# Scores placed by stage, row sums moved to GpSimd, and the last layer's finishing cut into five steps

### What is the reference?

```python
# attention layer (second of three; the first takes entity embeddings as values)
Wh = h @ W
e = leaky_relu((Wh @ a1)[:, None] + (Wh @ a2)[None, :])
scores = where(adj > 0, e, NEG_INF)
h_prime = softmax(scores, axis=1) @ Wh
x = layernorm(x + elu(h_prime))
...
# last layer
a = adj_mat.astype(x.dtype)
agg = einsum('ji,jd->id', a, x)
x = layernorm(x + relu(agg @ U.T / a.sum(axis=0)[:, None]))
```

### What was edited?

`by_relu` gets rules by stage: in the first layer 28 of 64 tiles go to VectorE in stages two to seven (24 before) and 48 in the eighth (24 before); in layers two and three 23 of 64 in the first seven stages (24 before), at other places within the stage; the eighth stages of layers two and three are as before. For layers two and three GpSimd adds the 64 blocks of features into one tile as they come, and one matmul of 64 columns takes the place of eight of 512. In the last layer `finish_columns` has five steps in place of two, each put behind one conversion of a block.

```diff
@@ -40,7 +40,9 @@
 HIGH_BITS = -4096
 ACT_BLOCKS = (0, 3, 6)
 DVE_BLOCKS = (1, 2, 4, 5, 7)
+COLUMN_STEPS = ((3, 0), (3, 3), (4, 0), (4, 3), (6, 1))
 NORM_BOUND = 8.25
+MAX_TILES = (2, 5, 7, 10, 13, 15, 19, 21, 24, 26, 31, 34, 37, 40, 43, 46, 49, 52, 55, 58, 60, 61, 63)
 
 
 def build(nc, x, adj, ent, W0, a0, W1, a1, W2, a2, UT, out):
@@ -69,6 +71,16 @@
             return True
         if L == LAYERS - 1 and s == NS - 1:
             return u < 2
+        if L == 0 and s == NS - 1:
+            return u % 4 == 0
+        if L == 0 and u >= TS // 2:
+            return u % 2 == 0
+        if L > 0 and s == 0 and SB <= u < 5 * SB:
+            return u % 4 != 2
+        if L > 0 and s == 0 and u >= 5 * SB:
+            return u % 2 == 0
+        if L > 0 and 0 < s < NS - 1:
+            return u not in MAX_TILES
         return u % 8 not in (2, 5, 7)
 
     relus_to, maxes_to = [], []
@@ -103,7 +115,7 @@
     S1_AT0, R2_AT0 = (58, 59), (60, 61)
     S1_AT, R2_AT = (59, 60), (61, 62)
     LATE_R2_AT = (49, 51)
-    HSUM_FROM = 38
+    HSUM_AT = 40
     EMPTY_AT, EMPTY_AT_FIRST = (44, 45), (59, 60)
     COLUMNS_AT = 31
     LAST_TROW_AT = {33: 0, 35: 1, 36: 2}
@@ -133,7 +145,7 @@
                 if two_part(S):
                     if L > 0 and u in LAST_TROW_AT:
                         count_fill(("trow", L, NS - 1, LAST_TROW_AT[u]))
-                    if L > 0 and u == HSUM_FROM + SB - 1:
+                    if L > 0 and u == HSUM_AT:
                         count_fill(("hsum", L))
                     if u == late_parts_at(S):
                         count_fill(("parts", version(S)))
@@ -461,8 +476,24 @@
                 blocks = slice(SB * c, SB * c + SB)
                 pool.wait_ge(pv_done, KT * L - TS + SB * (c + 1))
                 pool.wait_ge(x_done, NS * (L - 1) + c + 1)
-                pool.memset(x_aug[:, blocks, F - 1:F], 1.0)
+                pool.memset(x_aug[:, blocks, F - 1:F], 1.0).then_inc(aug_step, 1)
                 pool.tensor_copy(x_aug[:, blocks, 0:F - 1], x_cur[:, blocks, 0:F - 1]).then_inc(aug_done, 1)
+                pool.wait_ge(aug_step, NS * (L - 1) + c + 1)
+                pool.wait_ge(aug_done, NS * (L - 1) + c + 1)
+                if L > 1 and c == 0:
+                    pool.wait_ge(sums_split, L)
+                for b in range(SB):
+                    block = x_aug[:, SB * c + b, :]
+                    if c == 0 and b == 0:
+                        last = pool.tensor_copy(x_sum, block)
+                    else:
+                        last = pool.tensor_tensor(x_sum, x_sum, block, ALU.add)
+                    if b < SB - 1:
+                        then(last)
+                if c == NS - 1:
+                    last.then_inc(x_summed, 1)
+                else:
+                    then(last)
 
             pool.wait_ge(ent_in, 16)
             for g in range(SLOTS):
@@ -811,7 +842,11 @@
             def split_sums(L):
                 hs = e_o[:, 1, :]
                 dve.wait_ge(fill_done, fill_no[("hsum", L)] + 1)
-                dve.tensor_reduce(hs, misc.rearrange("p (b f) -> p f b", b=SB), AX_X, ALU.add).then_inc(fill_copied, 1)
+                if L == 0:
+                    last = dve.tensor_reduce(hs, misc.rearrange("p (b f) -> p f b", b=SB), AX_X, ALU.add)
+                else:
+                    last = dve.tensor_copy(hs, misc[:, 0:F])
+                last.then_inc(fill_copied, 1)
                 dve.wait_ge(fill_copied, fill_no[("hsum", L)] + 1)
                 then(split_parts(hs, [sum_parts[:, i, :] for i in range(PARTS)], e_o[:, 0, :]))
                 then(dve.tensor_scalar(sum_rows[:, :], sum_parts[:, 0, :], sum_at[:, 0:1], None, ALU.mult))
@@ -969,7 +1004,7 @@
                                 dve.wait_ge(st_done, S)
                                 split_t(L, slice(NB - SB, NB))
                                 columns(L, slice(NB - SB, NB)).then_inc(cols_done, 1)
-                            if u == HSUM_FROM + SB:
+                            if u == HSUM_AT + 2:
                                 split_sums(L)
                         if s == NS - 2 and L < LAYERS - 1 and u == COLUMNS_AT:
                             dve.wait_ge(st_done, S)
@@ -989,10 +1024,10 @@
             dve.sem_inc(parts_done, 1)
             S = NS * LAYERS
 
-            def from_bytes(g):
+            def from_bytes(g, blocks=DVE_BLOCKS):
                 at = 3 * CH + g
                 dve.wait_ge(chunk_in[slot_of[at]], 16 * fills_of[at])
-                for b in DVE_BLOCKS:
+                for b in blocks:
                     if g > 0:
                         dve.wait_ge(agg_step, SB * (g - 1) + b + 1)
                     dve.tensor_scalar(adj_f[:, b, :], chunk(at)[:, b, :], 0.0, None, ALU.is_le).then_inc(adj_done, 1)
@@ -1013,35 +1048,40 @@
 
             lin = [banks[:, 6 + i, 0:SB // 2 * FA].rearrange("p (b f) -> p b f", b=SB // 2) for i in range(2)]
 
-            def finish_columns(jc, k):
-                if k == 0:
+            def finish_columns(jc, i):
+                if i == 0:
                     dve.wait_ge(lin_ps_done, jc + 1)
                     dve.wait_ge(out_ready, jc)
-                    for i in range(2):
-                        part = slice(SB // 2 * i, SB // 2 * i + SB // 2)
-                        last = dve.reciprocal(e_small[:, 0, part], lin[i][:, :, F])
+                    for h in range(2):
+                        part = slice(SB // 2 * h, SB // 2 * h + SB // 2)
+                        last = dve.reciprocal(e_small[:, 0, part], lin[h][:, :, F])
                     then(last)
                     dve.tensor_scalar(e_small[:, 6, :], e_small[:, 0, :], 0.0, None, ALU.mult)
-                    for i in range(2):
-                        part = slice(SB // 2 * i, SB // 2 * i + SB // 2)
-                        last = dve.tensor_tensor(e_o[:, part, :], lin[i][:, :, 0:F],
+                if i == 1:
+                    for h in range(2):
+                        part = slice(SB // 2 * h, SB // 2 * h + SB // 2)
+                        last = dve.tensor_tensor(e_o[:, part, :], lin[h][:, :, 0:F],
                                                  e_small[:, 0, part].unsqueeze(2).to_broadcast([P, SB // 2, F]), ALU.mult)
                     then(last)
+                if i == 2:
                     dve.scalar_tensor_tensor(out=e_o[:, :, :], in0=e_o[:, :, :], scalar=0.0,
                                              in1=x_cur[:, SB * jc:SB * jc + SB, :], op0=ALU.max, op1=ALU.add)\
                        .then_inc(relu_done, 1)
+                if i == 3:
                     dve.wait_ge(relu_done, jc + 1)
                     dve.tensor_reduce(e_small[:, 1, :], e_o[:, :, :], AX_X, ALU.add).then_inc(sum_done, 1)
-                if k == 1:
+                if i == 4:
                     dve.wait_ge(sq_done, jc + 1)
                     dve.tensor_reduce(e_small[:, 3, :], e_x[:, :, :], AX_X, ALU.add).then_inc(var3_done, 1)
 
             for g in range(3, NS * NS):
-                from_bytes(g)
-                if g >= NS and g % NS in (1, 3):
-                    finish_columns(g // NS - 1, g % NS // 2)
-            for k in range(2):
-                finish_columns(NS - 1, k)
+                jc, r = g // NS, g % NS
+                for i in range(len(DVE_BLOCKS)):
+                    from_bytes(g, (DVE_BLOCKS[i],))
+                    if jc > 0 and (r, i) in COLUMN_STEPS:
+                        finish_columns(jc - 1, COLUMN_STEPS.index((r, i)))
+            for i in range(len(COLUMN_STEPS)):
+                finish_columns(NS - 1, i)
 
         @block.tensor
         def _(pe):
@@ -1235,14 +1275,10 @@
                         if two_part(S):
                             if L > 0 and u in LAST_TROW_AT:
                                 t_row_fill(L, NS - 1, LAST_TROW_AT[u])
-                            if L > 0 and HSUM_FROM <= u < HSUM_FROM + SB:
-                                i = u - HSUM_FROM
-                                if i == 0:
-                                    next_fill(("hsum", L))
-                                    pe.wait_ge(aug_done, NS * L)
-                                last = sum_features(i)
-                                if i == SB - 1:
-                                    last.then_inc(fill_done, 1)
+                            if L > 0 and u == HSUM_AT:
+                                next_fill(("hsum", L))
+                                pe.wait_ge(x_summed, L)
+                                pe.matmul(misc[:, 0:F], ones[:, :], x_sum, start=True, stop=True).then_inc(fill_done, 1)
                             if u == late_parts_at(S):
                                 parts_fill(version(S))
                             if L > 0 and u in LATE_R2_AT:
```

More of the change, by code:

```diff
@@ L248, in build @@
         x_aug = h_mem[:, :].rearrange("p (b f) -> p b f", f=F)
+        x_sum = wa_rows[:, 0, 0, :]
         acc_t = e_x[:, :, :].rearrange("p b f -> p (b f)")
@@ L344, in build @@
         aug_done = sem("aug_done")
```

(2 more changed lines are left out.)

### What did one profiled run look like?

The page is one execution under the profiler, slowest core; times in us unless marked ns, Lnnn a source line. Parts: engine busy times, 40 slices in busy tenths (PEclk is TensorE's granted clock), DMA queues, the critical chain, the costliest instruction groups (busy, mean ns, idle before and its releaser), DMA issues.

```text
span 3503.3 us, 86216 instructions
## 1 busy us (share of the span) xinstructions
PE 3293.2 (94%) x36868; PEld 1469.4 (42%) x36868; DVE 3078.4 (88%) x4890; ACT 3008.8 (86%) x3024; POOL 282.7 (8%) x286
## 2 busy tenths in 40 slices
PE   3899999999999999999999999989999999998997
PEld 2333333333333333344444443434444444445776
DVE  6988888888886889999999997999999999978887
ACT  1898888888888888999999999989999999987675
POOL 2001010010110000000000000000000000000332
PEclk8899999999999999999999999999999999999998
DMA  9998787887873111222222221112222222224662
GB/s 146 134 207 126 115 122 119 115 120 112 122 117 95 61 51 60 74 74 74 74 74 74 74 72 63 61 61 74 74 74 74 74 74 74 74 86 149 224 244 81
DMA packets 118080, 347.43 MB, mean 99 GB/s; under 512 B 15296, under 2 KB 84928, under 8 KB 84928
## 3 DMA queue, kind: packets, MB, share of 16 engines
q1 hardware_dynamic: 45984, 270.62, 21.1%
q0 software_dynamic: 67584, 67.12, 21.0%
q10 hardware_dynamic: 4128, 4.19, 0.6%
HBM read 474.02 MB, written 69.21 MB: 155 GB/s over the span
## 4 chain that ended last, share of the span: by engine, by line
PE 54%; ACT 19%; issue 16%; DVE 10%; POOL 0%; SPq 0%; DMA 0%; DVEq 0%; ACTq 0%; POOLq 0%
PE banks L1194 21%; ACT prob L602 13%; PE banks L1181 12%; PE banks L1293 7%; PE banks L1202 6%; PE banks L1169 4%; ACT banks L591 4%; DVE scrap L765 4%; DVE banks L841 3%; PE banks L1087 1%; ACT rows L514 1%; PE banks L1115 1%; PE banks L1156 1%; PE banks L1077 0%; PE banks L1142 0%
## 5 line engine op out<-in xcount | busy, mean ns | idle before, releaser
L765 DVE CUSTOM_DVE_ANT_0 scrap<-t_row,ring 128x1024 int8<-128x1024 f32 x1536 | 1814.9, 1221 | 8.6 <-ACT t_row L606 3.7
L1194 PE MATMUL banks<-prob,h_mem 128*64 128x512 f32 x6144 | 1622.5, 608 | 46.8 <-ACT prob L602 28.2
L602 ACT ACTIVATE prob<-banks,at_col 128x1024 f32<-128x1024 f32 x946 | 1051.1, 1112 | 176.6 <-PE banks L1181 170.9
L591 ACT ACTIVATE banks<-rows,tb_col 128x1024 f32<-128x1024 f32 x946 | 1056.8, 1117 | 11.3
L1181 PEld LDWEIGHTS banks<-big_diag,ring 128*64 128x64 fp8e4 x24576 | 764.1, 110 | 665.3 <-issue 418.4
L841 DVE SCALAR_TENSOR_TENSOR banks<-rows,nb_col 128x1024 f32<-128x1024 f32 x590 | 759.7, 1292 | 304.6 <-ACT prob L602 239.6
L1181 PE MATMUL banks<-big_diag,ring 128*64 128x128 bf16 x24576 | 973.1, 222 | 55.0 <-DVE banks L841 54.3
L602 ACT ACTIVATE prob<-banks,t_col 128x1024 f32<-128x1024 f32 x590 | 654.3, 1109 | 59.1 <-PE banks L1181 58.7
L1169 PEld LDWEIGHTS banks<-rows_sb,sel 3*128 3x128 bf16 x1892 | 88.8, 91 | 780.0 <-ACT banks L591 542.5
L1194 PEld LDWEIGHTS banks<-prob,h_mem 128*64 128x64 f32 x6144 | 307.6, 136 | 188.5 <-ACT prob L602 119.0
L1169 PE MATMUL banks<-rows_sb,sel 3*128 3x512 bf16 x1892 | 368.3, 386 | 5.2 <-ACT banks L591 4.2
(11 more groups left out here) (171 smaller groups left out, 945.0 us busy)
## 6 DMA issues: line engine op xcount, KB each, us to landing
ring<-mask_bytes SPq DMA_DIRECT2D x192, 1024.0 KB, 4.8
ring<-in_adj POOLq DMA_DIRECT2D x128, 512.0 KB, 12.4
mask_bytes<-ring SPq DMA_DIRECT2D x64, 1024.0 KB, 4.5
out_x<-x_cur SPq DMA_DIRECT2D x8, 256.0 KB, 3.8
prob<-in_L_gnn_a SPq DMA_DIRECT2D x6, 0.2 KB, 7.2
prob<-in_L_gnn_W SPq DMA_DIRECT2D x3, 16.0 KB, 7.2
h_mem<-in_L_gnn_entity_embs ACTq DMA_DIRECT2D x1, 0.2 KB, 13.4
x_cur<-in_x ACTq DMA_DIRECT2D x1, 0.2 KB, 24.2
```

The costliest lines, as they stand in the source:

```text
L591: act.activation(z(k), rows[:, S % 2, 0, :], ACT.Relu, bias=tb_col[:, lp, jb:jb + 1]).then_inc(relu_score, 1)
L602: act.activation(prob[:, k % PROBS, :], z(k), ACT.Exp, bias=shift[:, lp, jb:jb + 1]).then_inc(exp_done, 1)
L765: dve.tensor_tensor_reduce(scrap[:, no % 2, :], t_row[:, W * c:W * c + W], chunk(g)[:, b, :], 1.0, -3.0e38, ALU.subtract, ALU.max, part_ma ...
L1194: last = pe.matmul(banks[F * h:F * h + F, 6, :], x_aug[:, jb, :], prob[:, k % PROBS, BANK * h:BANK * h + BANK], start=fresh, stop=False, s ...
```

### How long did it take before?

| | |
|---|---|
| median of 3 runs | 3507.89 us (3507.72 to 3508.89) |
| profiled execution, its own time | 3505.11 us |
| its span | 3503.3 us |
| TensorE matmul busy | 3293.2 us (94%) |
| VectorE busy | 3078.4 us (88%) |
| ScalarE busy | 3008.8 us (86%) |
| GpSimd busy | 282.7 us (8%) |
| granted TensorE clock, mean | 0.984 |

### What was predicted before the run?

TensorE was taken to pace layer one's stages two to seven, VectorE its last; ScalarE and VectorE were equally busy in later middle stages. 9 - 3 + 4 + 7 + 14 = 31 us: 3507.9 to about 3477 us, range 3462 to 3498.

### Did it help?

Change in run time: -0.39%.

The changed kernel takes 3493.09 us (median of 6 runs, 3491.78 to 3495.74), the kernel before 3507.94 us beside it: ratio 0.9961, 95% interval 0.9951 to 0.9971, or 14.9 us.

What follows compares the result with a forecast made beforehand.

Steps and rivals of the forecast that it cites:

- Last layer, forecast 14 us: Last layer: VectorE's normalising lump pauses TensorE 3.23 us, seven times, 22.6 us; spreading it between conversions gains 14 us.
- First layer, stages two to seven, forecast 9 us: First layer, stages two to seven: TensorE sets the pace; four more VectorE scores a stage gain about 9 us.
- four tiles a stage at 0.39 us each: First layer, stages two to seven: each VectorE-made score spares TensorE two masking-row matmuls, 0.39 us; 1.6 us a stage.
- First layer, last stage, forecast a loss of 3 us: First layer, eighth stage: 24 more scores make VectorE the limit, 112 us against a 109 us stretch; 3 us added.
- GpSimd is nearly idle: First stages of layers two and three: GpSimd can take the sums from eight TensorE matmuls; 3.5 us off each layer.
- The first stages were forecast 7 us shorter: First stages of layers two and three: without the eight summing matmuls, 3.5 us less in each, 7 us.
- better spacing of the scores: Middle stages of layers two and three: better spacing beside the row finishing gains perhaps 0.3 us in each of twelve.
- The middle stages were forecast 4 us shorter: Layers two and three, twelve middle stages: one score moved to ScalarE and better spacing gain 4 us.
- one score trades 1.29 us against about as much: Middle stages, layers two and three: ScalarE and VectorE equally busy, 107 of 116 us; moving one score roughly breaks even.

### Why was the forecast right in direction and twice too large?

**What the measured outcome is made of.** The change made the kernel 14.9 us faster (3507.94 to 3493.09 us), and the main cause is the five-step finishing of the last layer: put alone into the kernel before, it took 3485.75 us against 3506.0, 20.3 us. The other two parts gave some of it back. The placed scores cost 6.3 us (finishing plus scores, with the sums still on TensorE, took 3492.05 us). The sums on GpSimd saved 8.8 us of matmuls and cost 8 to 10 us through slower VectorE work, so nothing was left.

**The steps that failed.** The forecast of 31 us less was the sum of 10 us for the placed scores (9 and 4 won, 3 lost), 7 us for the sums on GpSimd and 14 us for the finishing. The placed scores were the largest miss: priced by the busy time that they move from one engine to another, they were to win 10 us and cost 6. The sums were to win 7 us, with GpSimd's own work at no price, and won nothing. The finishing won 6 us more than forecast, which hid a part of this.

**Last layer, forecast 14 us, measured 19 to 20.** The mechanism was right as far as it went: VectorE normalised in one lump of 3.2 us after each group's linear matmuls, with no converted block ready for TensorE, and the lump is gone. The forecast took 14 of the 22.6 us of seven lumps, since VectorE was nearly as full as TensorE. But over the seven groups TensorE's idle time fell by only 9.5 us (20.2 to 10.7); a pause of 1.35 us a group remains, at the end of a wait for GpSimd's operation of 4.8 us. The rest came from a term that the sum put at nothing, the clock: each pause was followed by a stretch at 1.2 GHz, and without it the matmuls took 10.7 us less (224.4 to 213.7 us busy, granted clock 0.93 to 1.00). A group went from 35.3 to 36.4 us down to 32.9. That 14 lies so near 19 is in part luck, as one miss offset the other.

**First layer, stages two to seven, forecast 9 us, measured 2.4.** The step "four tiles a stage at 0.39 us each" took the busy time of two matmuls for their price; in the flow the pair moves the next work by 0.32 us. The larger miss was that TensorE does not set the pace to the end of a stage: VectorE does 2.1 us of preparation just before a score that TensorE then awaits for 1.05 us. In five of the six stages the gain of 1.4 us was lost in the last eight steps, where this wait stands, down to 0.16 us. This is read from the timelines; no run moved that score.

**First layer, last stage, forecast a loss of 3 us, measured 9.8.** The forecast compared 112 us of VectorE work with a stretch of 109 us. Such a sum has no price for order: VectorE's scores wait for ScalarE's exponentials (17.6 us in the stage), so it kept 18 us of waits and was late all the same. The 48 scores alone cost 5.5 us (157.5 to 163.0, without the adds). GpSimd's adds, which the forecast gave no price, brought another 4.3 (167.3), 1.6 of them in TensorE matmuls that took longer beside a stretch at 1.2 GHz; beside 24 scores the adds cost 0.3 (157.8).

**Layers two and three.** "GpSimd is nearly idle" was the step that failed for the sums: idle time of that engine is not free time for VectorE. Beside the adds a row maximum takes 1.33 us in place of 1.21. The last stage of layer two, which the forecast left out since its scores are as before, grew from 133.3 to 139.4 us; without the adds it is 133.3 again. Three other runs with the adds took 136.4 us there, so 3.1 us are theirs in every trace, and 3.0 go with a stretch at 1.2 GHz that only the changed kernel's trace has. The Trainium skill's page "SBUF — State Buffer", section "Who interferes with whom", says that a VectorE instruction with two inputs in SBUF contends with a GpSimd instruction that reads SBUF. The row maximum reads two SBUF tiles, and the trace agrees on that. It is 0.12 us longer, 10%, which is far less than one of the adds (1.0 us each on average); the page calls the shared ports an exclusive lock, and no run here shows for how much of an add it is held.

The first stages were forecast 7 us shorter and came 13.1 shorter in the two profiles; with the adds left out, the matmuls alone were worth 8.8 us in time. The better spacing of the scores also acts there: with the scores placed and the sums still on TensorE the two stages took 280.1 us together, 3.4 to 4.8 less than in the two runs with the old places. But one of these stages differs by up to 3 us between executions of the same instructions, and stretches at 1.2 GHz fall into these stages in both kernels, so that no exact share for the spacing is claimed.

The middle stages were forecast 4 us shorter and came 7.9 longer, nearly all in layer three (116.1 to 117.5 us a stage). There VectorE has less to do than in layer two (109.4 against 111.8 us busy in a stage before), and both a tile moved to ScalarE and the moved places cost: 24 scores at the new places took 116.8 us, at the old ones 116.1, each half of the loss. With the old rule in layer three alone the changed kernel took 3485.69 us, 5 to 7 us less. The reading "one score trades 1.29 us against about as much" held for layer two (117.4 to 117.5 us), without the 0.3 us that better spacing was to bring, and not for layer three. Why 24 scores fit the old places better there is open.

The forecast's range, 3462 to 3498 us, holds the time, and its likeliest value, 3477 us, is 16 us too low. In the two profiles, 10 us apart against the 31 of the forecast, the misses are 6.6 us in layer one's stages two to seven, 6.8 in its last stage, 11.9 in the middle stages of layers two and three and 6.1 in layer two's last stage, less 6.1 in the two first stages and 5.2 in the last layer: 20 us.

### What carries over to other kernels?

Before work is moved to an idle engine, ask what it shares with the busy one: GpSimd had 92% of the span free, and its adds cost as much beside VectorE as they saved on TensorE. Where an engine runs a fixed order, look at the few operations ahead of the one that others await, not at busy shares: a stage with 18 us of idle VectorE still lost 5.5 us to VectorE. A pause of TensorE can cost more than its own length: here the clock fell behind each one, and of the 20 us that cutting the lump into pieces paid, about half was TensorE's waiting and half the clock.

### What was not expected of the hardware?

- GpSimd's operation on 8 elements a partition lasted 4.82 us while VectorE ran eight conversions in a row, and 0.25 us with VectorE not converting. It did not get in between two of the eight.
- VectorE's row maximum (1024 elements a partition, two SBUF inputs) went from 1.21 to 1.33 us beside GpSimd's adds of 64 elements.
- One late score of VectorE, a wait of 2.43 us on TensorE, was followed by a stretch at 1.2 GHz in which four value matmuls took 1.98 us in place of 1.03; the stage was 3.0 us longer than in the three runs that have the same wait of 2.43 us and in which this stretch stayed away.
